# One product of the two attention projections, tile counts shared with ScalarE, and a new order of work ahead of the experts

## The chip, the core and the metric

The kernel runs on one core of one Trainium2 chip. The metric is device time in microseconds. The time before is 526.06 us, the median of three runs.

## What is computed

The reference adds two layers to x, of shape 4 x 512 x 512. The first is a learned adjacency over the 512 positions of each batch; the second is a mixture of eight experts with quantised weights. Cut to what matters:

```python
# layer 1, h = ctx_512 (4 x 512 x 128), adj_raw = layernorm(x)
Q = (h @ Wq.T) heads; K = (h @ Wk.T) heads
sim = einsum('bhnd,bhmd->bnm', Q, K) / (sqrt(d) * H)      # sum over heads: (h Wq^T)(h Wk^T)^T
threshold = top_k(sim, 153)[0][:, :, -1:]                  # the 153rd largest of each row of 512
A = sigmoid(sim) * (sim >= threshold); A = (A + A^T) * 0.5
x = x + (1 - gamma) * layernorm(x) + gamma * A
# layer 2, on y = layernorm(x), 2048 tokens of 512
combine = top-2 softmax weights of y @ router_w.T over E = 8 experts
for e in range(E):                                         # weights 1024 x 512, 1024 x 512, 512 x 1024
    gate, up = bitlinear(y, gate_w[e]), bitlinear(y, up_w[e])
    out += combine[:, e] * bitlinear(up * relu(gate)**2, down_w[e])
x = x + out
# bitlinear rounds weights to {-1, 0, 1} / scale, scale = 1 / mean|w|, and rows to 8 bits
```

## The kernel before

All engines are programmed by hand with semaphores; each engine runs its own stream in order. There are 24 weight matrices (eight experts, three each) of 128 x 4096 fp32, 2.10 MB each, numbered n = 0 to 23. They come in by SyncE's queue through four staging buffers (`load_weights`, L378); a load into a buffer waits until the matrix that was there has been rounded. For each matrix ScalarE sums the magnitudes (`magnitude`, L726, L731), TensorE adds these over the partitions (`weight_sums`, L526, into PSUM bank 7, in the groups of `together`, L327), VectorE makes the scale (`weight_scales`, L932), one of the two rounds it (`rounded`, ScalarE L734 with L738, VectorE L941 with L945), VectorE clips it (`clip`, L948, L951), and for n < 18 GpSimd's queue stores it as 1.05 MB of bf16 (L484). A store frees one of three `w_out` buffers for the matrix three numbers on (`target_free`, L347). The last six stay in SBUF.

Beside this weight stream runs the rest, in five stages:

- The start (to 42.6 us). x and the transposed context are loaded, TensorE projects q and k (L539, L540), ScalarE copies both (L750, L751), TensorE multiplies them (L550), ScalarE copies the 16 tiles of similarities (L745). VectorE takes statistics of the x tiles (`x_stats`) and of the similarities (`sim_stats`), and from them means, variances and inverse roots.
- The search (42.6 to 132.8 us). Four rounds of `count` (L1000). A round makes a new trial threshold per row, then VectorE counts in each of the 16 tiles how many similarities lie above it (L1018). In between, by the table at L1028, a round holds two roundings, three clips and three scales on VectorE; ScalarE has one rounding and three magnitudes.
- The adjacency (to 229.8 us), batch by batch for four batches of four tiles. VectorE makes diagonals of row scales (`row_scales`, L1077), finds the thresholds (`thresholds`, L1087), and masks the sigmoids (`adjacency`, L1110). TensorE adds x times its row scale (`x_term`, L560) and the masked sigmoids with their transpose (`adjacency_term`, L570) in banks 2 to 5. ScalarE adds a bias and writes x1 over x (`x1_out`, L767), copies TensorE's transposes of x1 (L778) and starts the store of x1. TensorE turns the transposes into router logits (L596). VectorE takes x1's statistics, maxima and minima (L1066, L1074, L1075). TensorE's order for a batch b is: sums for two matrices, then for each of four tiles the x product, the transposes of batch b - 1 and its logits, then the adjacency products (L604 to L612).
- The routing (to 260 us). Softmax and top two on VectorE, ranks on TensorE (L621 to L628), the first row of each expert by a prefix sum of eight numbers (L1205 to L1213), the quantised rows (`rows_made`, L1193, which SyncE stores), one-hots of places and tokens (L1236 to L1239), which 32 matrix products on TensorE (L633) turn into the list of tokens of each of 39 tiles, `tile_tokens` (L1269). GpSimd gathers rows by it.
- The experts (from 268 us). 39 tiles of 128 rows, each with 16 products into gate and up (L667), a square on ScalarE, a product and the quantising on VectorE (`step`, L1306), transposes (L677) and 8 products down (L687), then an adding scatter by GpSimd (L501).

The streams around the change:

## Time and profile before

| | us |
|---|---|
| median of three runs | 526.06 |
| lowest and highest | 521.16, 527.73 |
| the profiled execution, its own time | 524.02 |
| its span, first to last instruction | 522.3 |

| engine | busy us | share of the span |
|---|---|---|
| TensorE | 346.1 | 66% |
| VectorE | 441.4 | 85% |
| ScalarE | 355.1 | 68% |
| GpSimd | 133.9 | 26% |

The shares are means over stages that have different limits. From 42 to 133 us TensorE is almost idle; from 268 to 500 us it is the one that is full. So each stage is read by itself: which engine has no idle time in it, and what it waits for at the seams.

### The profile page before, as it was taken

How to read it: one execution, taken by the hardware profiler on the slowest of the kernel's cores; microseconds unless marked ns; L12 is line 12 of the kernel's file. 1: busy time of each engine (PE TensorE's matmuls, PEld its weight loads, DVE VectorE, ACT ScalarE, POOL GpSimd, SP SyncE). 2: the span in 40 equal slices, each digit the busy share in tenths (PEclk: the TensorE clock that was granted, in tenths of full speed). 3: DMA queues.
4: the chain of work that ended last, by engine and by line, in shares of the span. 5: the costliest groups of instructions: out<-in, count | busy, mean ns of one | idle time of the engine just before them, and what ended most of it. 6: DMA issues, size and time to landing. Idle time of an engine off the chain costs nothing.

```text
span 522.3 us, 7802 instructions
## 1 busy us (share of the span) xinstructions
PE 346.1 (66%) x1940; PEld 193.5 (37%) x1940; DVE 441.4 (85%) x1045; ACT 355.1 (68%) x424; POOL 133.9 (26%) x118
## 2 busy tenths in 40 slices
PE   5920000000288696961358999999999999999970
PEld 2410000000155464751324555444544555555430
DVE  5889997989799999988898888888878888888850
ACT  3689295655785958758646777767767777777740
POOL 6000100000010000000061434445444554554231
PEclk9975555555598888985559999999999999999995
DMA  6999999999949978350419966757765545444323
GB/s 188 379 429 345 380 376 402 408 408 407 398 168 424 418 285 334 105 219 1 164 45 387 337 151 175 163 116 205 212 169 121 85 69 83 70 65 76 44 41 40
DMA packets 24661, 116.10 MB, mean 222 GB/s; under 512 B 2929, under 2 KB 5233, under 8 KB 17713
## 3 DMA queue, kind: packets, MB, share of 16 engines
q1 hardware_dynamic: 12288, 76.74, 38.9%
q0 software_dynamic: 10224, 34.71, 26.9%
q10 hardware_dynamic: 2112, 4.19, 2.2%
q8 instruction: 20, 0.33, 0.3%
q14 instruction: 17, 0.13, 0.1%
HBM read 79.81 MB, written 35.83 MB: 221 GB/s over the span
## 4 chain that ended last, share of the span: by engine, by line
PE 35%; DVE 23%; issue 14%; DMA 13%; ACT 8%; POOL 4%; DVEq 0%; POOLq 0%; SPq 0%; ACTq 0%
PE bank L667 16%; PE bank L687 8%; DMA rounded_weights<-w_out 6%; DVE arena L1018 5%; ACT w_junk L731 3%; DMA arena<-x_in 3%; PE bank L565 3%; DVE w_out L945 3%; POOL arena L493 3%; DVE w_out L951 2%; DMA out<-arena,tile_tokens 2%; PE bank L677 2%; POOL out L501 1%; PE bank L588 1%; PE bank L596 1%
## 5 line engine op out<-in xcount | busy, mean ns | idle before, releaser
L667 PE MATMUL bank<-arena_w,arena 128*128 x624 | 142.9, 383 | 1.5 <-issue 1.3
L501 POOL DMA_INDIRECT out<-arena,tile_tokens x39 | 69.2, 1774 | 119.2 <-DMA out<-arena,tile_tokens 105.9
L731 ACT ACTIVATE w_junk<-arena_w 128x4096 int8<-128x4096 f32 x24 | 86.7, 3612 | 6.5 <-DMA arena_w<-upT_in 5.8
L667 PEld LDWEIGHTS bank<-arena_w,arena 128*128 128x128 bf16 x624 | 60.1, 99 | 68.2 <-issue 5.4
L532 PE MATMUL bank<-abs_part,ones_f 128*128 128x1 f32 (+2 forms) x36 | 9.4, 330 | 102.5 <-DVE wscale L939 58.0
L687 PE MATMUL bank<-arena_w,arena 128*128 x312 | 73.7, 379 | 1.4 <-ACT arena L836 1.3
L826 ACT ACTIVATE arena<-bank 128x512 f32<-128x512 f32 x78 | 46.7, 598 | 39.2 <-PE bank L667 39.2
L1286 DVE TENSOR_TENSOR arena<-bank,arena 128x512 f32<-128x512 f32 x78 | 53.6, 688 | 23.1 <-ACT arena L830 22.9
L493 POOL DMA_INDIRECT arena<-token_rows,tile_tokens x39 | 45.3, 1161 | 83.2 <-DMA token_rows<-arena 63.6
L484 POOL DMA_DIRECT2D rounded_weights<-w_out x18 | 10.3, 576 | 177.6 <-DVE w_out L951 177.4
L1293 DVE TENSOR_REDUCE arena<-arena 128x1 f32<-128x1024 f32 x39 | 47.6, 1220 | 4.0
L830 ACT ACTIVATE arena<-arena 128x512 f32<-128x512 f32 x78 | 49.2, 631 | 2.5
L738 ACT ACTIVATE w_out<-arena_w,wscale 128x4096 int16<-128x4096 f32 x7 | 26.0, 3709 | 34.2 <-DVE wscale L939 34.2
L532 PEld LDWEIGHTS bank<-abs_part,ones_f 128*128 128x128 f32 x36 | 8.2, 284 | 104.8 <-issue 64.9
L1018 DVE TENSOR_SCALAR_CACHE_REDUCE arena<-arena_w,now 128x512 f32<-128x512 f32 x64 | 44.2, 743 | 0.1
L844 ACT ACTIVATE arena<-bank,arena 128x512 f32<-128x512 f32 x39 | 26.8, 687 | 22.7 <-DMA out<-arena,tile_tokens 17.6
L836 ACT COPY arena<-bank 128x1024 bf16<-128x1024 bf16 x39 | 38.8, 995 | 2.1 <-PE bank L677 2.1
L687 PEld LDWEIGHTS bank<-arena_w,arena 128*128 128x128 bf16 x312 | 29.1, 98 | 29.5 <-issue 2.2
L1297 DVE TENSOR_SCALAR arena<-arena 128x1024 f32<-128x1024 f32 x39 | 30.5, 781 | 1.4
L945 DVE TENSOR_SCALAR w_out<-arena_w,wscale 128x4096 int16<-128x4096 f32 x11 | 25.9, 2352 | 5.2 <-DMA rounded_weights<-w_out 4.7
L1300 DVE TENSOR_SCALAR arena<-arena 128x1024 bf16<-128x1024 f32 x39 | 27.1, 696 | 2.2
L565 PE MATMUL bank<-arena 128*128 128x512 f32 x32 | 24.1, 864 | 7.1 <-ACT arena L770 7.1
(218 smaller groups left out, 584.7 us busy)
## 6 DMA issues: line engine op xcount, KB each, us to landing
rounded_weights<-w_out POOLq DMA_DIRECT2D x18, 1024.0 KB, 10.5
arena_w<-gateT_in SPq DMA_DIRECT2D x8, 2048.0 KB, 12.0
arena_w<-upT_in SPq DMA_DIRECT2D x8, 2048.0 KB, 9.9
arena_w<-downT_in SPq DMA_DIRECT2D x8, 2048.0 KB, 12.3
arena_w<-rounded_weights SPq DMA_DIRECT2D x12, 1024.0 KB, 7.5
arena_w<-rounded_weights SPq DMA_DIRECT2D x12, 512.0 KB
arena<-x_in SPq DMA_DIRECT2D x4, 1024.0 KB, 7.4
out<-arena ACTq DMA_DIRECT2D x4, 1024.0 KB, 8.5
```

The lines of the kernel that those rows point to most:

```text
L493: pool.indirect_dma_start(xr_f[i % ROWS_AHEAD], None, rows_dram[:, :], bass.IndirectOffsetOnAxis(ap=tile_tokens[:, i:i + 1], axis=0)).then ...
L501: pool.indirect_dma_start(sums[:, :], bass.IndirectOffsetOnAxis(ap=tile_tokens[:, i:i + 1], axis=0), y_sb[i % 2], None, compute_op=ALU.add ...
L565: last = nc.tensor.matmul(bank[2 + t][:, :], diag[b % 2][:, t, :], x_all[:, b * RT + t, :], start=True, stop=False)
L667: last = nc.tensor.matmul(bank[2 * hf + m][:, :], xT[par][:, k, :], slot_w[:, bass.ds(at + (m * WLEN + k * I + hf * 512), 512)], start=(k ...
L687: last = nc.tensor.matmul(bank[6 + par][:, :], aT[par][:, k, :], slot_w[:, bass.ds(at + (2 * WLEN + k * H), H)], start=(k == 0), stop=(k = ...
L731: nc.scalar.activation(w_junk[:, :], stage[stage_of[n]], ACT.Abs, accum_out=abs_part[:, n:n + 1]).then_inc(s_abs, 1)
L826: nc.scalar.activation(relu_sb[hf], bank[2 * hf][:, :], ACT.Relu).then_inc(s_act_order, 1)
L830: nc.scalar.activation(sq_sb[hf], relu_sb[hf], ACT.Square).then_inc(s_sq, 1)
L945: V.tensor_scalar(rounded_int(n), stage[stage_of[n]], wscale[:, n:n + 1], 1.0, ALU.mult, ALU.min).then_inc(s_w8[stage_of[n]], 1)
L1018: chain.note(V.tensor_scalar(junk[i % RT], sim[:, i, :], now[:, 0, i:i + 1], None, ALU.is_gt, ALU.add, accum_out=now[:, 1, i:i + 1]))
L1286: V.tensor_tensor(act_sb[:, hf * 512:(hf + 1) * 512], bank[2 * hf + 1][:, :], sq_sb[hf], ALU.mult).then_inc(s_act, 1)
L1293: chain(V.tensor_reduce(top, act_sb, AX.X, ALU.max, apply_absolute_value=True))
```

## The change

- Start. The host no longer transposes the projection weights; TensorE multiplies them once (128 x 128), ScalarE copies the product, and one projection per batch replaces two. The context itself is the right side of the similarities. All four context loads go first, then matrix 0, x 0 and 1, matrix 1, x 2 and 3. `magnitude(0)` comes between the similarities of batches 0 and 1. The statistics of x and of the similarities are reduced together, with three steps for both roots.
- Search. The similarities carry a factor of 2^-40. In rounds 0 to 2 ScalarE counts the last two tiles by sums of signs. ScalarE rounds two matrices of a round, VectorE one; the order of the clips is new, and one more matrix is clipped by the end. In rounds 0 and 1 ScalarE also makes the row scales of batches 0 and 1.
- Adjacency. ScalarE makes the row scales. VectorE's threshold needs one instruction where there were two. VectorE writes x1 out of PSUM and takes its maximum in the same instruction. TensorE does the four x products first, then the transposes and logits, then the sums of the weights, then the adjacency.
- Routing. A scan replaces the prefix sum; the one-hots are made in two halves; `rows_made` moves; the tokens come ahead of the tables; the last weight scales move ahead of the tokens.
- Experts. GpSimd waits for the stored x1 ahead of its first gathers. The second transposes move into the first tile's products. ScalarE rounds 22, VectorE 23.

The core of the diff:

```diff
@@ loads
+            for b in range(B):
+                load_ctx(b)
+            load_weights(0)
             load_x(0)
-            load_ctx(2)
-            load_ctx(3)
             load_x(1)
+            load_weights(1)
             load_x(2)
-            load_weights(0)
             load_x(3)
-            load_weights(1)
@@ TensorE
+            nc.tensor.matmul(bank[3][:, 0:D], wq_sb[:, :], wk_sb[:, :], start=True, stop=True).then_inc(s_product, 1)
...
             for b in range(1, B):
-                weight_sums(group(13 + 2 * b))
                 for t in range(RT):
                     x_term(b, t)
+                for t in range(RT):
                     transposes(RT * (b - 1) + t)
                     if t:
                         logits(RT * (b - 1) + t - 1)
                 logits(RT * b - 1)
+                weight_sums(group(13 + 2 * b))
                 adjacency_term(b)
...
-            pe.wait_ge(s_hot, 1)
             for n in range(PAIRED):
+                if n % HALF == 0:
+                    pe.wait_ge(s_hot, n // HALF + 1)
+                if n == HALF:
+                    weight_sums(group(21))
@@ ScalarE, search
             for j in range(COUNTS):
-                rounded(PER_ROUND * j)
-                for n in range(PER_ROUND * j + 2, PER_ROUND * j + 5):
-                    magnitude(n)
+                n = PER_ROUND * j
+                if j < 2:
+                    act.wait_ge(s_x_coefs, 1)
+                    act.wait_ge(s_sim, TT)
+                    row_scales(j)
+                if j < COUNTS - 1:
+                    signs_summed(j)
+                rounded(n + 2)
+                magnitude(n + 3)
+                magnitude(n + 4)
+                rounded(n + 3)
+                magnitude(n + 5)
@@ ScalarE, adjacency
             for b in range(1, B):
                 act.wait_ge(s_x1p, RT * b)
                 sigmoids(b)
+                rounded(12 + 2 * b)
                 x1_rows(b - 1)
-                rounded(14 + 2 * b)
                 if b < B - 1:
+                    row_scales(b + 1)
                     magnitude(15 + 2 * b)
                     magnitude(16 + 2 * b)
@@ VectorE, search
+            weight_scales(1)
+            clip(0)
             for j in range(COUNTS):
                 n = PER_ROUND * j
-                count({0: lambda: (weight_scales(n + 1), rounded(n + 1)),
-                       5: lambda: (clip(n + 1), clip(n)),
-                       8: lambda: (weight_scales(n + 2), rounded(n + 2)),
-                       12: lambda: clip(n + 2),
-                       TT - 1: lambda: weight_scales(n + 3)})
+                count({0: lambda: (weight_scales(n + 2), rounded(n + 1)),
+                       4: lambda: clip(n + 1),
+                       7: lambda: clip(n + 2),
+                       8: lambda: weight_scales(n + 3),
+                       12: lambda: weight_scales(n + 4) if j < COUNTS - 1 else None,
+                       TT - ON_ACT if j < COUNTS - 1 else TT - 1: lambda: clip(n + 3)}, j)
@@ VectorE, adjacency
+            def x1_out(i):
+                dve.wait_ge(s_x1p, i + 1)
+                V.tensor_tensor_reduce(x_all[:, i, :], bank[2 + i % RT][:, :], b1[:, i:i + 1].to_broadcast([P, H]),
+                                       1.0, LOWEST, ALU.add, ALU.max, x1_max[:, i:i + 1]).then_inc(s_x1, 1)
...
-                        chain.note(V.tensor_scalar(below[t % 2], sim[:, i, :], now[:, 0, i:i + 1], LOWEST,
-                                                   ALU.is_gt, ALU.mult))
+                        chain.note(V.scalar_tensor_tensor(below[t % 2], sim[:, i, :], now[:, 0, i:i + 1], sim[:, i, :],
+                                                          ALU.is_gt, ALU.subtract, reverse1=True))
                         marks.append(chain.n)
-                    for t in (2 * half, 2 * half + 1):
-                        chain.after(marks[t % 2])
-                        chain.note(V.tensor_tensor(below[t % 2], below[t % 2], sim[:, RT * b + t, :], ALU.add))
-                        marks[t % 2] = chain.n
...
             for b in range(1, B):
                 chain.restart()
                 thresholds(b)
+                for i in range(RT * (b - 1), RT * b):
+                    x1_out(i)
+                adjacency(b)
+                clip(12 + 2 * b)
                 weight_scales(group(13 + 2 * b))
-                adjacency(b)
                 rounded(13 + 2 * b)
-                x1_stats(b - 1)
-                x1_ends(b - 1)
+                for i in range(RT * (b - 1), RT * b):
+                    x1_stats(i)
+                x1_ends(RT * (b - 1), RT)
                 clip(13 + 2 * b)
-                if b < B - 1:
-                    row_scales(b + 1)
-                clip(14 + 2 * b)
+            clip(20)
@@ VectorE, routing
+            chain(V.tensor_tensor_scan(end, ones_f[:, 0:E], tiles, 0.0, ALU.mult, ALU.add))
...
-            rows_made(0)
-            rows_made(1)
...
+            for u, h in enumerate(halves):
+                if u:
+                    for b in range(1, B):
+                        rows_made(b)
+                chain.note(V.tensor_tensor(tile_hot[:, :, h], tile_wide[:, :, h], each(tile_of[:, h], TILES), ALU.is_equal))
+                V.tensor_tensor(place_hot[:, :, h], place_wide[:, :, h], each(place_in[:, h], P),
+                                ALU.is_equal).then_inc(s_hot_order, 1)
...
+            weight_scales(group(21))
+            dve.wait_ge(s_places, 1)
```

## Rows read from the trace of the kernel before

**Rows 1.** Windows of the search and a batch: length, engines, TensorE's granted clock, DMA share, GB/s.
```profile
42.50:63.90 21.40, 1.14 (x4) 1.00 (x4) 20.94 (x52) 10.56 (x6) 1.59 (x3) 0.50 0.97 363
85.40:109.60 24.20, 1.70 (x6) 1.50 (x6) 20.93 (x53) 14.72 (x7) 1.58 (x3) 0.50 1.01 418
176.00:200.00 24.00, 18.80 (x102) 13.29 (x101) 23.65 (x38) 17.85 (x18) 1.25 (x2) 0.86 0.89 343
```
**Rows 2.** Groups by line and shape: count, busy us, mean ns of one, idle before.
```profile
L731 ACT ACTIVATE w_junk<-arena_w 128x4096 int8<-128x4096 f32 x24 | 86.7, 3612 | 6.5 <-DMA arena_w<-upT_in 5.8
...
L1286 DVE TENSOR_TENSOR arena<-bank,arena 128x512 f32<-128x512 f32 x78 | 53.6, 688 | 23.1 <-ACT arena L830 22.9
...
L1018 DVE TENSOR_SCALAR_CACHE_REDUCE arena<-arena_w,now 128x512 f32<-128x512 f32 x64 | 44.2, 743 | 0.1
...
L738 ACT ACTIVATE w_out<-arena_w,wscale 128x4096 int16<-128x4096 f32 x7 | 26.0, 3709 | 34.2 <-DVE wscale L939 34.2
L945 DVE TENSOR_SCALAR w_out<-arena_w,wscale 128x4096 int16<-128x4096 f32 x11 | 25.9, 2352 | 5.2 <-DMA rounded_weights<-w_out 4.7
...
L951 DVE TENSOR_SCALAR w_out<-w_out 128x4096 bf16<-128x4096 int16 x18 | 21.6, 1222 | 0.1
...
L1115 DVE SCALAR_TENSOR_TENSOR arena<-arena_w,thr,arena 128x512 f32<-128x512 f32 x16 | 10.9, 743 | 0.0
...
L1074 DVE TENSOR_REDUCE x_max<-arena 128x4 f32<-128x2048 f32 x3 | 6.8, 2270 | 0.0
```
**Rows 3.** VectorE in order of time, start and search: start us, us, instruction.
```profile
28.32 2.47 DVE L969 BATCH_NORM_STATS2 st<-arena 128x6 f32<-128x512 f32 x4 [1.15 <-DMA arena<-x_in]
...
42.56 0.17 DVE L1004 TENSOR_SCALAR side<-now 128x16 int32<-128x16 f32 x1 [0.21 <-DVE now L995]
...
132.79 0.17 DVE L1034 TENSOR_SCALAR bad<-now 128x16 f32<-128x16 f32 x1
...
136.54 0.87 DVE L1082 TENSOR_SCALAR arena<-ident_f,a 128x128 f32<-128x128 f32 x4 [2.20 <-issue]
```
**Rows 4.** The chain that ended last, in the search: start us, us, what.
```profile
75.38 15.40 DMA rounded_weights<-w_out
```
**Rows 5.** VectorE in order of time, batch 2 of the adjacency stage, and the last batch.
```profile
176.57 0.19 DVE L1090 TENSOR_TENSOR pick<-iota_e,place 128x32 f32<-128x32 f32 x1
...
177.46 1.29 DVE L1101 TENSOR_TENSOR arena<-arena,arena_w 128x512 f32<-128x512 f32 x2
...
183.75 0.16 DVE L937 TENSOR_SCALAR wmean<-bank 128x2 f32<-128x2 f32 x1
...
199.15 0.19 DVE L1090 TENSOR_TENSOR pick<-iota_e,place 128x32 f32<-128x32 f32 x1
...
221.92 0.69 DVE L1066 BATCH_NORM_STATS2 st<-arena 128x6 f32<-128x512 f32 x1 [0.86 <-ACT arena L770]
```
**Rows 6.** TensorE in order of time, the same batch, first x product and first adjacency product.
```profile
182.33 2.04 PE L565 MATMUL bank<-arena 128*128 128x512 f32 x2 [2.36 <-ACT arena L770]
...
193.30 1.10 PE L575 MATMUL bank<-arena,g_ident 128*128 128x512 f32 x2
```
**Rows 7.** VectorE in order of time, routing and the first tile of the experts.
```profile
244.81 0.17 DVE L1205 COPY ends<-ends 128x8 f32<-128x8 f32 x1
...
245.89 0.17 DVE L1214 TENSOR_TENSOR first_row<-ends 128x8 f32<-128x8 f32 x1
...
249.76 0.81 DVE L1236 TENSOR_TENSOR w_out<-tile_wide,w_out 128x1248 bf16<-128x1248 bf16 x1
...
254.10 1.29 DVE L1197 TENSOR_SCALAR arena<-arena 128x2048 bf16<-128x2048 int16 x2
...
258.04 0.18 DVE L1260 CUSTOM_DVE_ANT_0 pair_words<-pair_words 128x36 uint16<-128x36 uint16 x1
...
259.83 0.20 DVE L1269 SCALAR_TENSOR_TENSOR tile_tokens<-w_out 128x39 int32<-128x39 f32 x1
...
275.90 1.22 DVE L1293 TENSOR_REDUCE arena<-arena 128x1 f32<-128x1024 f32 x1
```

More of the change, by code:

```diff
@@ L196, in build @@
         q_sb = [carve(N) for _ in range(2)]
[L197 removed]
+        diag_at = [carve(N) for _ in range(2)]
         sig = carve(RT * N).rearrange("p (t n) -> p t n", t=RT)
[L199 removed]
+        below = [carve(N) for _ in range(2)]
+        ctx_sb = [*below, *diag_at]
         iota_i = sig[:, 0, 0:E + 1 + TILES + P].bitcast(I32)
@@ L671, in gate_up @@
                     last.then_inc(s_gu, 1)
+                    if between and hf == 0:
+                        between()
             def act_T(i, par):
@@ L694, in _ @@
                 max_val=EXPERTS_IN * SLOT_B - 1, bass_reorder=False)[1]
+            first, second = expert(0), expert(1)
             rows_T(0)
-            rows_T(1)
-            gate_up(0, 0, expert(0))
+            gate_up(0, 0, first, between=lambda: rows_T(1))
             rows_T(2)
-            gate_up(1, 1, expert(1))
+            gate_up(1, 1, second)
             act_T(0, 0)
@@ L997, in _, with count @@
             dve.wait_ge(s_wide, 2)
-            def count(beside):
+            def count(beside, j):
                 above, not_above = side[:, 0, :], side[:, 1, :]
@@ L1013, in count @@
                 chain(V.tensor_tensor(now[:, 0, :], low[:, 0, :], nw[:, 2, 0, :], ALU.subtract))
+                shared = j < COUNTS - 1
+                if shared:
+                    V.tensor_scalar(minus_t[:, :], now[:, 0, TT - ON_ACT:TT], -1.0, None, ALU.mult).then_inc(s_points, 1)
+                own = TT - ON_ACT if shared else TT
                 marks = []
-                for i in range(TT):
+                for i in range(own):
                     if i >= RT:
@@ L1141, in _ @@
             V.engine_nop().then_inc(s_down_in, 32)
-            x1_stats(B - 1, ends=True)
+            x1_out(RT * (B - 1))
+            for i in range(RT * (B - 1), TT):
+                if i + 1 < TT:
+                    x1_out(i + 1)
+                x1_stats(i)
+                x1_ends(i, 1)
             chain.restart()
```

231 lines of the change are left out of this document (111 added, 120 removed).

## The prediction

> **What bounds the kernel now.** I read the page first, then a table of windows by stage, then the groups by line and shape, then each engine in order of time at the seams, and the chain that ended last. The busy shares mislead here: each stage has its own limit.
>
> In the search VectorE looks like the bound: 20.9 us of work in rounds of 21.4 to 24.2 us [rows 1]. But the DMA share in the same windows is 0.97 and 1.01. A round moves three matrices in (3 x 2.10 MB) and three out (3 x 1.05 MB), 9.44 MB; at 363 to 418 GB/s that is 26.0 to 22.6 us. The two limits lie on top of each other. The longest round holds a wait of VectorE for a store that took 15.4 us [rows 4].
>
> In the adjacency stage VectorE is full: 23.65 of 24.0 us [rows 1], and a batch takes 199.15 - 176.57 = 22.6 us of its time [rows 5]. TensorE works beside it, at a mean granted clock of 0.86 [rows 1]. Its part from the first x product to the first adjacency product takes 193.30 - 182.33 = 11.0 us, and its first x product, two instructions, takes 2.04 us [rows 6], after it has been idle.
>
> In routing, VectorE's small steps and TensorE follow one another, and from there to the first tile the sum goes by VectorE [rows 7]. The experts are TensorE's own; the change leaves their loop alone, so what is won or lost ahead of it is carried to the end.
>
> **The start.** The last x tile lands at 28.3 us [rows 3]. Ahead of it the new order puts one more matrix: context 1.05, x 4.2, two matrices 4.2, together 9.5 MB. At 400 GB/s, near the middle of [rows 1], from about 5 us, when the loads begin to flow, that is 28.8 us: 0.5 later, for two matrices in hand instead of one. TensorE's halved projections are ahead of this landing and earn nothing. Behind it VectorE still has two sets of four statistics (2.5 us each, the row at 28.32 in [rows 3]), then the chain of small instructions. Before, x 3's statistics ended at 30.8 and the first count began at 42.56 [rows 3]: 11.8 us, of which 2.5 are the last statistics of the similarities and 0.3 a scale. The other 9.0 are two passes through the chain, by the code 43 dependent steps, 0.21 each. Merged they are 28: 5.9 us; then `weight_scales(1)` and `clip(0)`, 1.5 us. So 28.8 + 4.9 + 5.9 + 1.5 = 41.1: 1.4 earlier, and one clip ahead.
>
> **The search.** VectorE's round: before, without its waits, 20.9 + 0.5 of gaps = 21.4. The change takes out two tiles at about 0.67 (743 ns less the overlap) and one rounding of 2.3 [rows 2], and adds 0.4 for handing over: 21.4 - 1.3 - 2.3 + 0.4 = 18.2; the last round keeps its tiles and has a scale less, 18.7. The four together need 73 us. ScalarE's round: three magnitudes of 3.8 (3612 ns, and a short read of the sum), two roundings of 3.7 [rows 2], and two sums of signs. No row shows a sum of signs; from below it is the count's 0.67, from above the magnitude's 3.8 as a whole; I take 0.8, since its form is the magnitude's with an eighth of the elements. That is 11.4 + 7.4 + 1.6 = 20.4 us, and ScalarE is now ahead of VectorE as a limit. The row scales, four instructions of 128 x 128 that take VectorE 0.9 [rows 3], go to ScalarE at 1 to 1.2 a batch, and in round 0 it waits for the trial points anyway.
>
> But the DMA engines decide. The search ends when matrix 12 is clipped; ScalarE rounds it behind the magnitude of matrix 13. By the landing of 13 the engines have moved context, x, fourteen matrices (29.4 MB) and nine or ten stores (10 MB): 44.7 MB, 112 us at 400 GB/s from 5 us: 117. Then 3.8 + 3.7 + 1.1 gives 125.6. Before, it ended at 132.8 [rows 3]. So the search wins 7.2 us in all, with the start's 1.4 in it. At 418 GB/s VectorE's own 73 us decides, with its one or two waits: 123.
>
> The skill bears on this: "Trainium Kernel Development and Optimization", Key Constraints, says that transfers from SyncE's, ScalarE's and GpSimd's queues all run on the same 16 engines and interleave. The trace agrees (share 1.01 with loads and stores together, [rows 1]). By that rule, work moved between compute engines buys nothing once the share is 1; that is the slow rival below.
>
> **The adjacency stage.** Up to the second batch: 3.75 us from the end of the search to the next work stay [rows 3]. Then VectorE loses the two row scales (0.9 each), two clips (1.1 each, [rows 2]), and part of its thresholds. There two tiles take about 0.8 for the first instruction (up to 177.46) and 1.2 for the second [rows 5]; the merged one has the form of L1115, 743 ns, about 0.66 in a row [rows 2], 1.3 for two. That saves 0.65, twice a batch, 1.3. Together 5.3 us. So batch 1 starts 7.2 + 5.3 = 12.5 us earlier.
>
> In a batch VectorE's own work falls: thresholds -1.3, row scales -0.9, the maxima -2.3 [rows 2]; x1 out of PSUM is new, four times. No row shows this instruction. Below: L1286, a two-input operation from PSUM of the same size, 688 ns; above: that and a reduction of 128 x 512, a quarter of L1074's 2270, 1.26 us. I take 0.7, as counting with an accumulator costs no more than an operation without (743 for both L1018 and L1115, [rows 2]). 22.6 - 4.5 + 2.8 = 20.9 us of work.
>
> The skill would set x1 the other way: "VectorE: DVE Perf Modes", Specifications, places VectorE nearer SBUF and ScalarE nearer PSUM. In this trace VectorE's 688 ns from PSUM are no worse than its 743 from SBUF [rows 2]; by that rule the move would cost a little, and the trace bears it out so little that I give it nothing.
>
> What counts is a wait. `weight_sums(13 + 2b)` stood ahead of the x products and now stands behind the logits; VectorE asks for it right after the first clip, and its rounding, the statistics, the minima and the second clip are queued behind that wait; the next batch's thresholds and x1 too. From the batch's start: thresholds took 183.75 - 176.57 = 7.2 [rows 5], now end at 5.9; x1's first tile at 6.6; TensorE then needs its 11.0 us [rows 6] and 0.5 for the sums: 18.1. VectorE is there at 5.9 + 2.8 + 2.7 + 1.1 = 12.5. It waits 5.5 us. Behind the wait: scale 0.3, rounding 2.3, statistics 2.4, minima 2.2, clip 1.1, 0.1: 8.4. A batch takes 26.6 us instead of 22.6. TensorE is idle for about 8 us before each batch's first x product, so its 11.0 with a slow first product is the right row: [rows 6] follows such a stretch too. In batch 1 it has just worked; I take 25.6. The four x products in a row do not shorten the chain: they must be done before the first transposes.
>
> So batches 1 to 3 take 25.6 + 26.6 + 26.6, and `clip(20)` 1.1, 79.9 us; before, three batches of 22.6 = 67.8 us led up to 221.92 [rows 5]. The loss is 12.1 of the 12.5 won. The last batch has a maximum less and x1 more: even. The routing starts where it did, within 0.5 us.
>
> **Routing and the first tile.** The scan for the prefix sum: 245.89 - 244.81 = 1.1 down to 0.2. `rows_made(0)` moves under the wait for the ranks and (1) behind the first half: 1.2 (1.29 for two, [rows 7]). The one-hots start 2.1 us earlier. Now: one-hots 254.10 - 249.76 = 4.3, then TensorE's 32 products and four steps, 5.9, to 260.0 [rows 7]. Then: first half 2.2, three `rows_made` 1.9, second half 2.2, half of the products 2.5, the steps 1.0: 9.8 to 10.0, against 10.3. The tokens are 2.4 earlier. Behind them VectorE has the tables (255.39 to 258.22, 2.9, [rows 7]) in place of scales that are already made (0.5) and of one rounding (2.3) that is now ScalarE's: even. But TensorE's first tile is ready by then, so the second product no longer waits 0.9 for ScalarE. The first quantising starts at 275.9 now [rows 7], then 2.4 + 0.9 - 0.1 = 3.2 earlier. If the halves lose speed by their shorter rows, 1 us of that goes; I keep 2.9.
>
> **The sum.** 524.0 - 0.4 - 2.9 = 521 for an execution like the profiled one (its own time 524.0; the median of the three runs is 2.0 above). I predict **522 us** against the median. For the mechanism alone, with DMA at 390 to 418 GB/s and x1 at 0.7 to 1.3 us (2.4 more in the last batch, covered elsewhere by the wait), the range is 517 to 527.
>
> **The rivals.**
> - *TensorE quicker by its grouped x products.* If the clock comes up to 2.4 GHz earlier in a batch, four x products at about 0.95 and 5.2 for the rest give 9.0 instead of 11.0: three batches win 6, 516 us. For it: the later x products of the trace are short. Against: it is idle ahead of them. Chance 0.14.
> - *The wait for the sums does not open.* If TensorE is that far ahead, or VectorE's path is longer elsewhere, batches go by VectorE's 20.9 us: 3 x 5.5 = 16.5 less, less 1 for batch 1: 506 us. It decides once the sums come by 12.5 us into a batch. Against: 11.0 from the first x product. Chance 0.24.
> - *Slower: the stores hold the rounds.* Now both of ScalarE's roundings and VectorE's one want a `w_out` buffer, and the last clip of a round is stored only at its end. If stores take 15.4 us [rows 4] in each round, each round is as the longest of before, 24.2 [rows 1]: 41.1 + 96.8 = 137.9 instead of 125.6, 12.3 more: 534 us. It decides once a store lasts more than the 12 to 14 us between a clip and the next use of its buffer. Chance 0.14.
> - The forecast: 0.48.
>
> **The numbers.** Within 2% (516 to 537, about what a measurement of this kernel can tell from no change) lie the forecast, most of the first rival and most of the slow one. Faster by over 2%: the second rival, some of the first: 0.27. Slower by over 2%: the upper part of the slow one, 0.09. Within: 0.64. The range from 505 to 533 takes in the second rival's 506 and stops short of the slow one's 534.
>
> **What the new profile would show.** The first count at about 41; the search's last count ends at 125 to 126, with DMA shares near 1; ScalarE hardly idle in rounds 1 and 2. In each batch VectorE idle for 4 to 6 us ahead of the scale, released by TensorE's sums; batches of 26 to 27 us; the statistics of the last batch where they were, at about 222. The tokens 2 to 3 us earlier. Wrong would be: batches of 21 us, no idle time at the scale, or a search that ends where it did.

## The result and the profile after

| | before | after |
|---|---|---|
| runs, median (us) | 524.82 | 534.29 |
| lowest to highest (us) | 521.16 to 527.73 | 529.36 to 536.48 |
| ratio of the runs | | 1.0154, 95% interval 1.0093 to 1.0216 |
| profiled execution, own time / span (us) | 524.0 / 522.3 | 536.48 / 534.7 |

The kernel became slower by 1.5%, and at 534.29 us lies above the predicted range, which ended at 533. The median before now takes in a fourth run. The two medians are 1.8% apart, inside the interval of the ratio. Executions that took over 1.5% more than the fastest of their kernel are left out of the ratios but not of the medians, and three profiles below are of such executions: the fourth buffer of experiment 5, and the first and the last version of experiment 7. All times of single rows are from the profiled executions, which lie 12.4 us apart, where the medians lie 9.5 apart.

VectorE lost 25 us of work and the end came later. Windows of the kernel after, to set beside [rows 1] (length, engines, TensorE's granted clock, DMA share, GB/s): a first round, a third round, and a batch of the adjacency stage.

```profile
43.40:62.80 19.40, 1.17 (x4) 1.00 (x4) 17.34 (x50) 17.54 (x11) 1.60 (x3) 0.50 0.89 342
84.30:107.50 23.20, 1.76 (x6) 1.50 (x6) 17.65 (x49) 19.60 (x13) 1.59 (x3) 0.50 1.01 431
170.00:194.00 24.00, 18.24 (x80) 12.54 (x79) 17.09 (x33) 15.21 (x16) 1.06 (x2) 0.72 0.75 271
```

In the third round neither VectorE (17.65 of 23.2) nor ScalarE (19.60) is full, and the DMA engines are. In the batch no engine is full, the DMA share is 0.75, and TensorE's mean granted clock fell from 0.86 to 0.72: engines that wait for one another.

VectorE in order of time, the start and the end of the search (as [rows 3]): statistics of x 0, x 2 and x 3, the first clip, the first round, the end of the search, the next work.

```profile
17.84 2.47 DVE L1015 BATCH_NORM_STATS2 st<-arena 128x6 f32<-128x512 f32 x4 [2.80 <-DMA arena<-x_in]
...
28.19 2.47 DVE L1015 BATCH_NORM_STATS2 st<-arena 128x6 f32<-128x512 f32 x4 [0.51 <-DMA arena<-x_in]
30.88 2.47 DVE L1015 BATCH_NORM_STATS2 st<-arena 128x6 f32<-128x512 f32 x4 [0.23 <-DMA arena<-x_in]
...
42.26 1.21 DVE L997 TENSOR_SCALAR w_out<-w_out 128x4096 bf16<-128x4096 int16 x1
43.38 0.17 DVE L1048 TENSOR_SCALAR side<-now 128x16 int32<-128x16 f32 x1
...
128.95 0.17 DVE L1089 TENSOR_SCALAR bad<-now 128x16 f32<-128x16 f32 x1
132.26 0.19 DVE L1135 TENSOR_TENSOR pick<-iota_e,place 128x32 f32<-128x32 f32 x1 [1.77 <-issue]
```

ScalarE's roundings in the rounds, the three that waited for a store:

```profile
68.06 3.71 ACT L758 ACTIVATE w_out<-arena_w,wscale 128x4096 int16<-128x4096 f32 x1 [0.60 <-DMA rounded_weights<-w_out]
...
91.29 3.71 ACT L758 ACTIVATE w_out<-arena_w,wscale 128x4096 int16<-128x4096 f32 x1 [3.50 <-DMA rounded_weights<-w_out]
...
113.07 3.71 ACT L758 ACTIVATE w_out<-arena_w,wscale 128x4096 int16<-128x4096 f32 x1 [3.48 <-DMA rounded_weights<-w_out]
```

VectorE in order of time, the adjacency stage (as [rows 5]): starts of batches 1 to 3 (L1135), the scales that they wait for (L983), and the end of the stage (L958; in the kernel before the same step stood at 229.88).

```profile
144.54 0.18 DVE L1135 TENSOR_TENSOR pick<-iota_e,place 128x32 f32<-128x32 f32 x1
...
161.62 0.16 DVE L983 TENSOR_SCALAR wmean<-bank 128x2 f32<-128x2 f32 x1 [4.92 <-PE bank L544]
...
170.06 0.19 DVE L1135 TENSOR_TENSOR pick<-iota_e,place 128x32 f32<-128x32 f32 x1
...
188.85 0.16 DVE L983 TENSOR_SCALAR wmean<-bank 128x2 f32<-128x2 f32 x1 [6.63 <-PE bank L544]
...
197.29 0.18 DVE L1135 TENSOR_TENSOR pick<-iota_e,place 128x32 f32<-128x32 f32 x1
...
216.08 0.16 DVE L983 TENSOR_SCALAR wmean<-bank 128x2 f32<-128x2 f32 x1 [6.63 <-PE bank L544]
...
233.35 0.19 DVE L958 TENSOR_TENSOR nw<-st 128x16 f32<-128x16 f32 x1
```

TensorE in batch 2 (as [rows 6]): the four x products, the sums, the first adjacency product.

```profile
176.74 5.42 PE L580 MATMUL bank<-arena 128*128 128x512 f32 x8 [5.52 <-DVE x_max L1120]
...
188.25 0.56 PE L544 MATMUL bank<-abs_part,ones_f 128*128 128x2 f32 x2
188.67 2.06 PE L590 MATMUL bank<-arena,g_ident 128*128 128x512 f32 x2
```

From the first x product to the sums are 11.5 us, and VectorE stands for 6.63 of them. The scale comes 18.8 us into the batch, the next batch 8.4 us behind it.

VectorE, routing and first tile (as [rows 7]): tokens, end of the tables, the first tile's two products, the first quantising. Below it TensorE's first transposes, after and before.

```profile
261.25 0.20 DVE L1291 SCALAR_TENSOR_TENSOR tile_tokens<-w_out 128x39 int32<-128x39 f32 x1
...
264.34 0.18 DVE L1309 CUSTOM_DVE_ANT_0 pair_words<-pair_words 128x36 uint16<-128x36 uint16 x1
...
280.48 0.69 DVE L1327 TENSOR_TENSOR arena<-bank,arena 128x512 f32<-128x512 f32 x1 [5.69 <-ACT arena L876]
282.07 0.69 DVE L1327 TENSOR_TENSOR arena<-bank,arena 128x512 f32<-128x512 f32 x1 [0.64 <-ACT arena L876]
282.87 1.22 DVE L1334 TENSOR_REDUCE arena<-arena 128x1 f32<-128x1024 f32 x1
```

```profile
273.07 0.59 PE L669 MATMUL bank<-ident_b,arena 128*128 128x128 bf16 x4 [12.61 <-issue]
```

```profile
265.73 0.61 PE L651 MATMUL bank<-ident_b,arena 128*128 128x128 bf16 x4 [6.37 <-DMA arena<-token_rows,tile_tokens]
```

The transposes start 11.8 us behind the tokens instead of 5.9, and what ends TensorE's idle time is no longer the gather but "issue": its own sequencer. Between the tables' end (264.5) and the transposes TensorE only reads the 18 values of `words` and the two first experts into registers: 8.5 us.

Where the 12.4 us are: at the end of the search 3.8 us won instead of 7.2; at the end of the adjacency stage 3.5 lost; at the tokens 1.4 lost; at the first quantising 7.0 lost; and 5.4 more in the experts' loop, whose code is the same.

### The profile page after: what moved, and what is told of

Its sections match the earlier page's. It is cut to its first block, busy times and chain, and to the rows that moved or that the text cites. A ratio compares the mean times of both kernels' runs of the same rounds, so it can differ in the third digit from the quotient of the medians.

```text
span 534.7 us, 7739 instructions
## 1 busy us (share of the span) xinstructions
PE 352.5 (66%) x1907; PEld 199.2 (37%) x1934; DVE 416.1 (78%) x1007; ACT 370.5 (69%) x438; POOL 130.4 (24%) x118
## 4 chain that ended last, share of the span: by engine, by line
PE 37%; DVE 26%; issue 14%; DMA 13%; ACT 5%; POOL 3%; SPq 1%; POOLq 0%; DVEq 0%; ACTq 0%; another core or an unknown queue 0%
PE bank L685 18%; PE bank L707 8%; DMA rounded_weights<-w_out 5%; DMA arena<-x_in 5%; DMA out<-arena,tile_tokens 3%; PE bank L580 3%; ACT w_junk L751 3%; PE bank L611 2%; PE bank L697 2%; DVE w_out L991 2%; DVE arena L1141 2%; DVE arena L1066 2%; DVE m L1146 2%; DVE st L1126 2%; DVE x_min L1130 2%
## 5 line engine op out<-in xcount | busy, mean ns | idle before, releaser
L685 PEld LDWEIGHTS bank<-arena_w,arena 128*128 128x128 bf16 x624 | 60.5, 99 | 72.0 <-issue 10.1
L544 PE MATMUL bank<-abs_part,ones_f 128*128 128x1 f32 (+2 forms) x36 | 10.1, 351 | 89.1 <-ACT w_junk L751 77.8
L504 POOL DMA_INDIRECT arena<-token_rows,tile_tokens x39 | 43.4, 1112 | 91.8 <-DMA token_rows<-arena 64.2
L758 ACT ACTIVATE w_out<-arena_w,wscale 128x4096 int16<-128x4096 f32 x11 | 40.7, 3698 | 7.6 <-DMA rounded_weights<-w_out 7.6
L1066 DVE TENSOR_SCALAR_CACHE_REDUCE arena<-arena_w,now 128x512 f32<-128x512 f32 x58 | 40.3, 740 | 0.0
L896 ACT COPY arena<-bank 128x512 bf16<-128x512 bf16 x39 | 22.5, 578 | 12.2 <-PE bank L669 12.2
L580 PE MATMUL bank<-arena 128*128 128x512 f32 x32 | 20.1, 787 | 13.8 <-DVE x_max L1120 13.8
## 6 DMA issues: line engine op xcount, KB each, us to landing
arena_w<-upT_in SPq DMA_DIRECT2D x8, 2048.0 KB, 11.8
```

What stands on the lines that cost most here:

```text
L504: pool.indirect_dma_start(xr_f[i % ROWS_AHEAD], None, rows_dram[:, :], bass.IndirectOffsetOnAxis(ap=tile_tokens[:, i:i + 1], axis=0)).then ...
L685: last = nc.tensor.matmul(bank[2 * hf + m][:, :], xT[par][:, k, :], slot_w[:, bass.ds(at + (m * WLEN + k * I + hf * 512), 512)], start=(k ...
L758: nc.scalar.activation(rounded_int(n), stage[stage_of[n]], ACT.Copy, scale=wscale[:, n:n + 1]).then_inc(s_w8[stage_of[n]], 1)
L1066: chain.note(V.tensor_scalar(junk[i % RT], sim[:, i, :], now[:, 0, i:i + 1], None, ALU.is_gt, ALU.add, accum_out=now[:, 1, i:i + 1]))
```

## The experiments

The runs were made on three chips. Each kernel stands beside runs of the kernel before on the same chip, which had medians of 529.8, 528.8 and 527.3 us there. So ratios to the kernel before are compared, not microseconds. A quotient of two ratios compares a kernel with the changed kernel. "Search end" is the row that stands at 128.95 above.

### 1. The sums ahead of the x products again

```diff
             for b in range(1, B):
+                weight_sums(group(13 + 2 * b))
                 for t in range(RT):
                     x_term(b, t)
...
                 logits(RT * b - 1)
-                weight_sums(group(13 + 2 * b))
                 adjacency_term(b)
```

> The changed kernel with one line put back: TensorE adds up the weights' magnitudes ahead of the four x products of a batch, no longer behind the logits. Theory (VectorE, the full engine of this stage, stands behind that sum): its waits of 4.92, 6.63 and 6.63 us ahead of the scales go, batches 1 to 3 take 20.5 to 21.5 us instead of 25.5 to 27.2, the routing starts 16 to 18 us earlier, and the whole comes out near 517 us, 1.5% under the kernel before. Rival (TensorE's cold chain from x1 to the adjacency is the real limit and VectorE's wait only shows it): the wait moves to the next x1 or the next masks, batches stay above 25 us, and the time moves by less than 4 us.

Measured: ratio 0.9804 (0.9694 to 0.9915), where the changed kernel has 1.0154. The quotient with the changed kernel's is 0.966, 18 us. VectorE's batch starts and the end of the stage:

```profile
144.93 0.19 DVE L1135 TENSOR_TENSOR pick<-iota_e,place 128x32 f32<-128x32 f32 x1
...
165.90 0.18 DVE L1135 TENSOR_TENSOR pick<-iota_e,place 128x32 f32<-128x32 f32 x1
...
187.17 0.18 DVE L1135 TENSOR_TENSOR pick<-iota_e,place 128x32 f32<-128x32 f32 x1
...
219.26 0.19 DVE L958 TENSOR_TENSOR nw<-st 128x16 f32<-128x16 f32 x1
```

The waits for the sums are gone, a batch takes 21.0 and 21.3 us (the prediction's work of a batch was 20.9), and the stage ends 14.1 us earlier. So one line turned a version that is faster than the kernel before into one that is slower.

### 2. The same line moved in the kernel before

The counterpart, in the kernel before:

```diff
             for b in range(1, B):
-                weight_sums(group(13 + 2 * b))
...
                 logits(RT * b - 1)
+                weight_sums(group(13 + 2 * b))
                 adjacency_term(b)
```

> The kernel before with the one part alone that the first run takes away: its sums of the weights' magnitudes moved from ahead of the x products to behind the logits. Theory (VectorE stands behind them): VectorE reaches the scale at the end of its thresholds, 7.2 us into a batch, and TensorE's sums now come only after the logits, so it waits 8 to 10 us in each of three batches; the time rises by 18 to 30 us, to some 543 to 555. Rival (the sum's place does not matter, another wait bounds the stage): within 4 us of before.

Measured: ratio 1.0135 (1.0027 to 1.0243), about 7 us, less than half of the 18 that were expected at least. VectorE's waits for the sums, batches 1 to 3:

```profile
170.35 0.16 DVE L937 TENSOR_SCALAR wmean<-bank 128x2 f32<-128x2 f32 x1 [9.16 <-PE bank L532]
...
194.26 0.16 DVE L937 TENSOR_SCALAR wmean<-bank 128x2 f32<-128x2 f32 x1 [1.58 <-PE bank L532]
...
218.16 0.16 DVE L937 TENSOR_SCALAR wmean<-bank 128x2 f32<-128x2 f32 x1 [1.35 <-PE bank L532]
```

Only the first wait is long. TensorE's first x products of batches 1 and 2 show why the others are not; VectorE's own batches start at 154.04 and 185.53 here:

```profile
159.62 2.04 PE L565 MATMUL bank<-arena 128*128 128x512 f32 x2 [2.94 <-ACT arena L770]
...
184.98 1.10 PE L565 MATMUL bank<-arena 128*128 128x512 f32 x2 [2.94 <-ACT arena L770]
```

In batch 1 TensorE starts 5.6 us behind VectorE's batch start, and VectorE waits 9.16 us. ScalarE writes x1 in this kernel, not VectorE in its turn, so it and TensorE get ahead of VectorE during that wait: in batch 2 TensorE starts 0.55 us ahead of VectorE's batch start. In the changed kernel VectorE writes x1 itself behind its thresholds, TensorE starts 6.7 us behind the batch start in batch 2 (176.74 against 170.06), and no lead can build up. So with x1 on ScalarE nearly all of the price is paid once (9.2, 1.6 and 1.4 us of waits, the stage 10.1 us longer), and with x1 on VectorE it is paid in each batch (4.9, 6.6 and 6.6, the stage 14.1 us longer than in experiment 1). The moved line costs time by itself; it takes both parts of the change to make it cost in every batch.

### 3. The tables, in both kernels

In the changed kernel, the whole block of the tile tables goes ahead of `dve.wait_ge(s_places, 1)`:

```diff
             weight_scales(group(21))
+            for b in range(B):
+                dve.wait_ge(s_x1_stored[b], 16)
+            chain.note(V.tensor_copy(ends_i[:, 0, :], end))
...
+            V.engine_nop().then_inc(s_tables, 1)
             dve.wait_ge(s_places, 1)
```

> The changed kernel with one block put back: the tables are made ahead of VectorE's wait for the placed tokens. Theory (TensorE reads the tables into its registers, which takes some 8 us, and since the tables moved behind the tokens nothing covers it): the first transposes of routed rows, at 273.1 us now, come 3 to 4 us earlier, with the tables 3 us earlier, and the time falls by 3 to 4 us. Rival (TensorE waits for the gathered rows or for VectorE, not for its registers): the first transposes keep their distance of 11.6 us to the tokens, and the time stays within 1 us.

Measured: ratio 1.0056 (1.0007 to 1.0104), 5 us less than the changed kernel by the quotient, though the two intervals just touch; in the profile the first transposes come 3.0 us earlier and the first quantising 2.4 (280.51).

```profile
270.03 0.58 PE L669 MATMUL bank<-ident_b,arena 128*128 128x128 bf16 x4 [9.49 <-issue]
```

The tables end at 261.5 in this profile, and again 8.5 us pass. And the kernel before with its tables behind the tokens:

```diff
             for b in range(B):
                 dve.wait_ge(s_x1_stored[b], 16)
+            dve.wait_ge(s_places, 1)
...
+            V.engine_nop().then_inc(s_tokens, 1)
...
             V.engine_nop().then_inc(s_tables, 1)
-            dve.wait_ge(s_places, 1)
...
-            V.engine_nop().then_inc(s_tokens, 1)
```

> The kernel before with one edit, the changed kernel's order: VectorE makes the tile tables behind `tile_tokens`, no longer while TensorE forms the one-hot products. Theory (TensorE's reads of the tables into registers, some 8 us, then stand behind the tables, and nothing covers them): tokens as before or 0.5 us earlier, the end of the tables 3 us later than in the kernel before (about 261), TensorE's first transposes at 261 + 8.5 = 269.5 instead of 265.7, the first quantising about 3 us later, the whole 1.006 of the kernel before. Rival (the first transposes wait for the gathered rows, and the reads are hidden anyway): transposes stay at 265 to 266, whole time 0.999 to 1.001.

Measured: ratio 1.0107 (1.0018 to 1.0196), 5.7 us. The transposes move from 265.73 to

```profile
270.84 0.59 PE L651 MATMUL bank<-ident_b,arena 128*128 128x128 bf16 x4 [11.04 <-issue]
```

while the tokens stay (260.38 against 259.83), and the first quantising comes at 280.32 instead of 275.90. The tables ended at 263.6, 7.25 us ahead of the transposes: 18 reads here, the two experts being read later in this code, so 0.40 us a read. In the kernel before, this puts the end of the reads, by estimate, at 258.2 + 7.25 = 265.5, and the transposes started at 265.73. So its gather and its reads ended at nearly the same time, and nothing in its idle time named the reads.

### 4. The reads themselves

```diff
-            words = nc.values_load_multi_w_load_instructions(...)
             first, second = expert(0), expert(1)
             rows_T(0)
...
             gate_up(1, 1, second)
+            words = nc.values_load_multi_w_load_instructions(...)
             act_T(0, 0)
```

> The changed kernel with one edit: TensorE reads the 18 values of `words` into its registers behind the issue of the second tile's gate and up products, no longer ahead of the first transposes; the two experts of the first tiles are still read ahead. Theory (the reads of the 18 values held the first transposes, not the gather): transposes start when the gathered rows are there, about 5.9 us behind the tokens, near 267 instead of 273, first quantising 4 to 6 us earlier; the 18 reads then stall TensorE's issue behind products already queued, so that between nothing and 7 us comes back: whole time 0.988 to 1.000 of the changed kernel. Rival (the gather or the experts' reads hold them): transposes at 272 to 273 as now, time the same or worse.

Measured: ratio 1.0134 (1.0041 to 1.0227), the changed kernel's within the intervals. TensorE's first transposes, and the place where the reads now stand:

```profile
264.94 0.59 PE L669 MATMUL bank<-ident_b,arena 128*128 128x128 bf16 x4 [5.62 <-DMA arena<-token_rows,tile_tokens]
...
283.55 1.01 PE L697 MATMUL bank<-ident_b,arena 128*128 128x128 bf16 x8 [5.49 <-issue]
```

The transposes are 8.1 us earlier and wait for the gather; the first quantising starts at 275.06, 7.8 earlier. Of both, 1.1 us stand ahead already at the tokens (260.11), so 6.7 of the 7.8 belong to the reads. The reads come back as a stall of 5.49 us behind the second tile. So the reads held the first tile, and a block of 18 of them costs wherever it was put. The last kernel of experiment 7 reads the values one by one instead.

### 5. The search: stores, rate, shared counting

A fourth buffer for rounded weights:

```diff
-    OUTS = 3
+    OUTS = 4
...
-                dve.wait_ge(s_kept[s], 16 * (KEPT // OUTS))
+                dve.wait_ge(s_kept[s], 16 * len(range(s, KEPT, OUTS)))
```

> The changed kernel with a fourth buffer for stored weights, so that rounding doesn't wait for the store three matrices back. Theory (ScalarE's two waits of 3.5 us for stores in the second and third round make the rounds long): these waits are gone, VectorE's clips follow earlier, the search ends 3 to 7 us sooner (near 124), the whole 0.987 to 0.994. Rival (loads and stores together run at the rate of about 430 GB/s that the rounds show, and the waits only stand for it): ScalarE waits for the next load instead, search end within 1 us of 129, whole time 0.998 to 1.002.

Measured: search end 126.06, 2.9 us earlier; ratio 1.0071 (1.0018 to 1.0125), 0.992 of the changed kernel's. The profile of another version with four buffers (the second of experiment 7) has 126.66, while those of experiments 1, 3 (its first) and 4, with three buffers and the changed kernel's code up to there, have 129.23, 128.98 and 127.78. ScalarE's waits for stores are gone. In their place, in the last round, it waits for a load, that of matrix 13:

```profile
117.58 3.62 ACT L751 ACTIVATE w_junk<-arena_w 128x4096 int8<-128x4096 f32 x1 [2.49 <-DMA arena_w<-upT_in]
```

So three buffers instead of four cost two to three us, and then the loads, which come at the rate of the DMA engines, are the limit. More bytes in the same kernel:

```diff
                 pool.dma_start(w_dram[n, :, :], w_out[s][:, :].bitcast(BF16)).then_inc(s_kept[s], 16)
+                if n < 12:
+                    pool.wait_ge(s_wide, 2)
+                    pool.dma_start(extra_dram[n, :, :], place_wide[:, :, :].rearrange("p a b -> p (a b)")[:, 0:WLEN // 4]).then_inc(s_extra, 16)
```

> The changed kernel; GpSimd also stores a quarter of a block (0.26 MB, constants) behind each of the first twelve stores of rounded weights, into memory that nobody reads: 3.1 MB more in the search and just behind it. Theory (in the search the DMA engines' rate of some 430 GB/s sets the pace): the search, which holds ten of these, ends 2.6 MB / 430 GB/s = 6 us later, near 135, and the whole is 1.010 to 1.015 of the changed kernel. Rival (engines and their waits set it, and the rate only follows): search end within 1.5 us of 129, the whole within 0.3%.

Measured: search end 133.54, 4.6 us later; ratio 1.0287 (1.0204 to 1.037), 1.013 of the changed kernel's. At 430 GB/s the 2.6 MB were worth 6 us, and most of it shows. Over the whole search the engines moved 409 GB/s in the changed kernel and 410 with the extra stores, at shares of 0.98 and 0.99: the added bytes met a rate that did not rise. The extra stores also stand in the queue of the stores that free the buffers, and ScalarE's waits for these grew from 7.6 to 11.7 us; this run alone does not tell the rate from the queue. And VectorE counting all tiles itself again:

```diff
-                shared = j < COUNTS - 1
+                shared = False
...
-                if j < COUNTS - 1:
-                    signs_summed(j)
```

> The changed kernel with ScalarE's counting of two tiles taken back: VectorE counts all sixteen in every round, as before the change. VectorE has 1.3 us more of work in three rounds, ScalarE 1.4 us less. Theory (loads and stores set the rounds): the search ends within 1 us of 129, the whole 0.998 to 1.002 of the changed kernel. Rival (VectorE's clips set when matrices leave): the search ends 2 to 4 us later. Second rival (ScalarE's signs hold its roundings): 1 to 4 us earlier.

Measured: search end 129.73, 0.8 us later; ratio 1.0205 (1.0127 to 1.0283), which overlaps the changed kernel's interval. The 0.8 us are less than the profiles with the same code up to there differ among themselves (127.8 to 129.2), so no gain of the shared counting is shown. Where ScalarE had 4.2 us less of counting in the three rounds, its waits for stores grew from 7.6 to 11.7 us: the search went by the stores, and not by the work of either engine.

### 6. The start

```diff
             load_x(1)
-            load_weights(1)
             load_x(2)
             load_x(3)
+            load_weights(1)
```

> The changed kernel with the second weight matrix loaded behind all four x tiles instead of between the second and the third. Theory A (the landing of x 3 at 30.9 us, two matrices behind the context, alone made the first count round start at 43.4): x 3 lands 2.2 us earlier or more, the first round starts near 41.2. Theory B (x 0, behind the first matrix, lands at 17.8 and from there VectorE has seven sets of statistics in a row, 2.4 us each, with 0.7 us of waits between them): the x 3 statistics start at 30.1 whatever lands, and the first round starts only 0.5 to 0.8 us earlier, near 42.7. ScalarE's second magnitude, at 28.4, has to wait some 2 to 4 us for its matrix in either case.

Measured in one run, 538.26 us as a whole: VectorE's statistics of x 2 and x 3 in a row, without a wait, and the first round:

```profile
27.72 4.83 DVE L1015 BATCH_NORM_STATS2 st<-arena 128x6 f32<-128x512 f32 x8
...
42.57 0.17 DVE L1048 TENSOR_SCALAR side<-now 128x16 int32<-128x16 f32 x1
```

0.8 us earlier (the other profiles of the changed kernel's start lie between 43.1 and 44.2): theory B. What sets the start is x 0, which lands at 17.84 behind the first matrix, and the seven sets of statistics that VectorE does from there on. The search ended at 131.64, 2.7 us later than in the changed kernel, although it began earlier: the second matrix came late to ScalarE, 3.62 us of wait.

### 7. Versions without the two losses

Experiments 1 and 3 together, in the changed kernel:

> Both of these lines put back in the changed kernel. The two waits lie in stages that follow each other, so the gains should add: 19 to 22 us under the changed kernel, about 513 to 515 us, 2% under the kernel before. If either gain is hidden by the other's stage the sum is smaller.

Measured: 515.21 us (509.11 to 519.12), ratio 0.9668 (0.9561 to 0.9774). The gains add up, and this version beats both kernels. With the fourth buffer and the reads of experiment 4 on top:

> Changed kernel with all edits that helped or may: weight sums ahead of the x products, tables ahead of the wait for the one-hot products, a fourth buffer for stored weights, and the 18 values of `words` read behind the second tile's products. The first two alone gave 0.967 of the kernel before. If the other two each give what their theories say, 3 to 7 us and 2 to 6 us more, the ratio is 0.945 to 0.955; if neither does, 0.965 to 0.97.

Measured: ratio 0.9831 (0.973 to 0.9933), worse than both ranges that were expected. In its profile the third tile is quantised at 278.07, where the first of these versions has 276.78: the stall for the block of reads stands in between. With one read for each pair of tiles instead:

```diff
             for j in range(PAIRS):
+                word = pe.value_load(pair_words[0:1, 0, j:j + 1], min_val=0, max_val=EXPERTS_IN * SLOT_B - 1)
```

> Changed kernel with weight sums ahead of the x products, tables ahead of the wait for the one-hot products, a fourth buffer for stored weights, and each of the 18 values of `words` read by itself, at the head of its pair of tiles, where products are still queued on TensorE. Against the version with the 18 reads together behind the second tile's products, the stall of 5.5 to 6.1 us is expected to go (18 reads of some 0.5 us, one in 11.7 us, under queued products), so 0.955 to 0.965 of the kernel before. Rival (each read drains the queue, 1 us or more a pair): 18 us come on top, ratio 0.99 to 1.0.

Measured: 515.12 us (508.36 to 518.01), ratio 0.9717 (0.9601 to 0.9833): no better than the first of the three, although its third tile is quantised 5.9 us earlier (270.84 against 276.78). The gain is gone by the end of the loop, and the profile shows where. TensorE's first products of every second tile, one pair of tiles apart, in this version:

```profile
427.25 3.62 PE L685 MATMUL bank<-arena_w,arena 128*128 x16 [0.39 <-issue]
...
439.30 3.62 PE L685 MATMUL bank<-arena_w,arena 128*128 x16 [0.18 <-issue]
...
451.47 3.62 PE L685 MATMUL bank<-arena_w,arena 128*128 x16 [0.26 <-issue]
```

and in the first of the three versions:

```profile
426.05 3.62 PE L685 MATMUL bank<-arena_w,arena 128*128 x16
...
437.77 3.62 PE L685 MATMUL bank<-arena_w,arena 128*128 x16
...
449.47 3.62 PE L685 MATMUL bank<-arena_w,arena 128*128 x16
```

A pair takes 12.1 us instead of 11.7, as the median of all pairs in the loop too (12.10 against 11.72, and 11.72 to 11.73 in each other profile), and the products that follow a read are just as long. So each single read costs 0.4 us behind queued products as well, 18 of them about 7 us, which is what the block costs. This rests on one profile.

How much a loop differs without such a cause: in the profiles of eleven kernels that have the same loop (all but the three named with the result), the time from the third tile's quantising to the end lies between 236.0 us (the kernel before) and 242.0 us (experiment 4). The changed kernel has 241.5, but without the shared counting, and with all the rest of the change, it has 236.1, and the kernel before has 241.6 with its sums moved and 240.8 with its tables moved. So the 5.4 us that the changed kernel's profile shows in the loop can't be put down to the change. In the changed kernel and in those two, one step from a tile to the next, begun between 381 and 388 us, takes 10.6 to 11.2 us where 5.85 is usual; no step of the kernel before is over 7.4. In that place of the changed kernel GpSimd waits longest for a scatter to land:

```profile
391.19 1.59 POOL L512 DMA_INDIRECT out<-arena,tile_tokens  x1 [7.71 <-DMA out<-arena,tile_tokens]
```

Whether this wait makes the long step, and why a scatter lands late in one profile and less so in another, was not tried and stays open.

## Why the prediction was wrong

The step that failed is the fifth below: the tile tables moved behind the tokens were priced as even, and the first tile came some 6 us later than by that step. The forecast was 522 us and 522.3 - 0.4 - 2.9 = 519.0 for the span; it was 534.7. The 15.7 us between, in the prediction's steps:

- **The start: a term left out, without weight in the sum.** It set the first round by the landing of x 3 (28.8, it was 30.9) and gave 41.1; it began at 43.38. The chain behind the statistics was right: from 35.87 to the last of its instructions at 41.53 are 5.7 us, for the predicted 5.9. But even a punctual x 3 would have been taken up at 30.1, since VectorE's queue had started only at 17.84 (experiment 6). The work queued behind x 0, which the change put behind a matrix, was not counted. The start is 2.3 us late, but by the forecast's own sum the landing of matrix 13 sets the end of the search, not the start; experiments 5 and 6 bear this out (count from 43.58 and end at 126.06; count from 42.57 and end at 131.64).
- **The search: the mechanism was right in the main, a term too small.** DMA decides, as predicted: 407 GB/s from 5 to 117 us, for the 400 taken. But ScalarE waited 3.5 us twice for a store to free a buffer, its magnitude of matrix 13 started only at 120.47, without a wait for the load, and the search ended at 128.95 instead of 125.6, 3.4 us late. With a fourth buffer ScalarE does wait for matrix 13, up to 117.58 where the forecast had 117, and the search ends at 126.06: the forecast's path. So the changed kernel took the slow rival's path, the stores that hold the buffers, at some 3 us and not at 12.3. Signs took 0.71 us each and a short read of the sum (0.8 was taken), and VectorE's work in a full round was right: 17.65 us and gaps for 18.2. Counting on ScalarE instead of VectorE showed no gain. The Trainium skill's rule that the prediction cites ("Trainium Kernel Development and Optimization", Key Constraints), that transfers from SyncE's, ScalarE's and GpSimd's queues share the same 16 DMA engines, agrees with this: the share over the search was 0.98 with loads and stores together.
- **The adjacency stage: right.** Batches of 25.5, 27.2 and 27.2 us came for 25.6, 26.6 and 26.6; waits of 4.92, 6.63 and 6.63 for 5.5; x1 out of PSUM took 686 ns with the maximum in it, for 0.7. From the end of the search to the end of the stage 104.4 us passed; by the prediction's sum 103.9: 97.1 before, 5.3 won, 12.1 lost. The rival "the wait does not open" fell, and so did "TensorE quicker": from the first x product to the adjacency products 11.9 us passed, 5.3 for the four x products and 6.7 behind them, where that rival had 3.8 and 5.2. The prediction priced the wait rightly in its own kernel; experiment 2 adds that the moved sums alone cost 9.2 us once and 1.5 in the other batches, and that x1 on VectorE makes them cost their price in each batch.
- **Routing up to the tokens: right**, 2.05 us gained within it for 2.4.
- **Tables behind the tokens "even": this is the step that failed.** The working looked at VectorE alone, where 2.9 us of tables take the place of 2.8 of other work. Who waits for the tables was not asked. TensorE reads 20 values from them before its first transposes, 8.5 us, and this had been hidden behind the one-hot products and the gather. Predicted were 3.2 us won at the first quantising beyond the stage, of which 2.9 were kept; it was 3.5 lost. That is 6.4 us of the miss, 0.3 of them at the tokens and 6.1 here. With the 18 reads put behind the second tile the first quantising came back by 6.7 us (experiment 4).
- **The loop: 5.4 us** in this profile, in a stretch that differs by up to 6 us between profiles of kernels with the same loop. In the runs the change is 8 us by the ratio, and 7.0 stood at the first quantising.

So 3.4 us come from the search, 0.5 from the stage, 6.4 from routing and the reads, and 5.4 from the loop. The range missed because the slow side held one rival alone. That rival's 534 us is near the measured time by luck: its mechanism gave some 3 of its 12.3 us, and the rest came from the reads and the loop, which it knows nothing of.

## What to carry to other kernels

When a block is moved on the engine that makes it, ask who reads its result, and count the reader's whole path to its next useful instruction, reads into registers among it; an idle time that names a DMA can hide a second condition that ends a fraction of a microsecond earlier. A small product that another engine asks for belongs ahead of a long chain on TensorE; if that chain itself begins with the asking engine's output, the wait comes back in each pass (here 4.9, 6.6 and 6.6 us), where otherwise most of it was paid once (9.2, then 1.6 and 1.4). A start is set by the first late arrival and the queue behind it as well as by the last arrival.

## What was unexpected in the hardware

- Reading a value of an SBUF tile into a TensorE register took 0.40 us each in a block of 18 (7.2 us), and 8.5 us for 20. A block stalled TensorE (5.5 us) even where products were queued ahead of it, and a single read at the head of a pair of tiles made the pair 0.4 us longer (12.10 us for 11.72).
- VectorE's addition out of PSUM that also keeps the row maximum costs 686 ns for 128 x 512, as the plain two-input operation does with one input in PSUM (688, [rows 2]) or with both in SBUF (686, L1101 of the kernel before), and the short read of the maximum (83 ns) lies under the next one.
- The experts' loop, with the same code, differed by up to 6.0 us between profiles; in the changed kernel its longest single wait, GpSimd's for a scatter to land, was 7.71 us.
